# The bias of the last convolution taken off TensorE, statistics spread over other steps, and loops over samples unrolled, in a fused GroupNorm and axial attention kernel

## The edit

TensorE no longer multiplies a bias row into u, and the tiles, the setup and the VectorE form that used it are gone. In the first 15 samples u is finished with ScalarE's relu in steps 6, 8, ..., 24 and in 25, 26 and 27, and by two VectorE instructions in all other steps. The pieces of statistics keep to steps 6 to 23, but as 2, 2, 2, 2, 1 repeated three times and then 2, 2, 1, in place of fourteen 2s and four 1s. ScalarE and VectorE run all 16 samples as straight code; TensorE runs one loop of four steps over nearly all 512 steps. SyncE and GpSimd keep their loop over samples.

```diff
-MEASURED = [2] * 14 + [1] * 4
-FULL = [7, 9, 11, 13, 15, 17, 19]
-SCALAR = [6, 8, 10, 12, 14, 16, 18, 26, 29]
+MEASURED = [2, 2, 2, 2, 1] * 3 + [2, 2, 1]
+SCALAR = [6, 8, 10, 12, 14, 16, 18, 20, 22, 24, 25, 26, 27]
...
+        def unrolled(step, sample, last):
+
+            for i in range(-LEAD, 0):
+                step(i, i % 4, 0, i, 0)
+            for s in range(B):
+                sample(s, s % 2, (s + 1) // 2 + 1 if s < B - 1 else None)
+            for i in range(N, last + 1):
+                step(i, i % 4, 0, i - N, B)
...
                     for w in range(PAIR):
                         last = product(u_ps[:, w * H:(w + 1) * H],
-                                       ([(bias16[:, :], ones[:, :])] if biased else []) +
                                        [(values[par][:, w * HALVES + b, :], pT[par][:, half, w, :, b, :])
...
-            def sample(s, buf, loads):
-                base = s * PAIRS
...
-                static(0, 4)
-                if loads is None:
-                    loop(4, PAIRS - 4)
-                    static(PAIRS - 4, PAIRS)
-                else:
-
-                    static(4, 6)
-                    loop(6, 18, (0, 2))
-                    static(18, 20, (18,))
-                    loop(20, PAIRS)
-
-            samples(pe, lambda i, at, buf, p, s: step(i, at, False), sample, N + 1)
+
+            for i in range(-LEAD, 4):
+                step(i, i % 4)
+            with pe.Fori(4, N - 4, 4) as i:
+                for n in range(4):
+                    step(i + n, n)
+            for i in range(N - 4, N + 2):
+                step(i, i % 4)
...
-            samples(act, step, sample, N)
+            unrolled(step, sample, N)
...
                     wait(dve, u_in_psum, i - 2)
-                    if isinstance(p, int) and p in SCALAR and loads is not None:
+                    if loads is not None and p in SCALAR:
                         wait(dve, scalar_relu_done, s * len(SCALAR) + SCALAR.index(p) + 1)
-                        nc.vector.tensor_tensor(place, place, u_hw, ALU.add).then_inc(y_done, 1)
-                    elif isinstance(p, int) and p in FULL and loads is not None:
-                        nc.vector.scalar_tensor_tensor(place, u_hw, 0.0, place, ALU.max, ALU.add).then_inc(y_done, 1)
                     else:
                         nc.vector.tensor_scalar(u_ps[:, :], u_ps[:, :], b_raw[:, 3:4], 0.0,
                                                 ALU.add, ALU.max).then_inc(relu_done, 1)
                         wait(dve, relu_done, relus(i, p, s, loads))
-                        nc.vector.tensor_tensor(place, place, u_hw, ALU.add).then_inc(y_done, 1)
+                    nc.vector.tensor_tensor(place, place, u_hw, ALU.add).then_inc(y_done, 1)
...
-            samples(dve, step, sample, N + 2)
+            unrolled(step, sample, N + 2)
```

More of the change, by code:

```diff
@@ L100, in build @@
         bq_scaled = sb("bq_scaled", [C, 1])
-        b_row, b_hi, b_lo = sb("b_row", [33, C]), sb("b_hi", [33, C], F16), sb("b_lo", [33, C], F16)
-        bias16, ones = sb("bias16", [128, C], F16), sb("ones", [128, H], F16)
         pieces = sb("pieces", [C, PIECES, 6])
@@ L128, in build @@
         ident_done, wT_in_psum, wT_done = sem("ident_done"), sem("wT_in_psum"), sem("wT_done")
-        row_zero, row_in, bias_done = sem("row_zero"), sem("row_in"), sem("bias_done")
         half_done, bq_done = sem("half_done"), sem("bq_done")
@@ L249, in qkv_passes, with step @@
                 return [(wT_hi[:, m, :], hi), (wT_lo[:, m, :], hi), (wT_hi[:, m, :], lo)]
-            def step(i, at, biased):
+            def step(i, at):
                 par, nxt, after = at % 2, 1 - at % 2, (at + 1) % 4
@@ L300, in _ @@
             pe.wait_ge(wT_done, 3)
-            pe.wait_ge(bias_done, 6)
-            def sample(s, buf, loads):
-                base = s * PAIRS
[L306 to L313, removed]
-                static(0, 4)
-                if loads is None:
-                    loop(4, PAIRS - 4)
-                    static(PAIRS - 4, PAIRS)
-                else:
-                    static(4, 6)
-                    loop(6, 18, (0, 2))
-                    static(18, 20, (18,))
-                    loop(20, PAIRS)
-            samples(pe, lambda i, at, buf, p, s: step(i, at, False), sample, N + 1)
+            for i in range(-LEAD, 4):
[5 more added lines that the diff above has]
+                step(i, i % 4)
         @block.scalar
@@ L388, in _ @@
                 act.dma_start(b_raw[:, n:n + 1], b_dram.rearrange("(c a) -> c a", a=1)).then_inc(params_in, 16)
-            act.wait_ge(row_zero, 1)
-            for row in (0, 32):
-                act.dma_start(b_row[row:row + 1, :], bfc.rearrange("(a c) -> a c", a=1)).then_inc(row_in, 16)
             act.wait_ge(params_in, 8 * 16)
@@ L508, in relus @@
             def relus(i, p, s, loads):
[L510 to L514, removed]
+                passed = sum(n <= p for n in SCALAR) if loads is not None else 0
+                return i + 1 - BEHIND - min(s, B - 1) * len(SCALAR) - passed
             def step(i, at, buf, p, s, measured=(), loads=None, statistic=None):
@@ L585, in sample @@
                         step(base + p, p % 2, buf, p, s, [next(numbers) for _ in range(count)], loads, parts.get(p))
-            nc.vector.memset(b_row[:, :], 0.0).then_inc(row_zero, 1)
-            nc.vector.memset(ones[:, :], 1.0).then_inc(bias_done, 1)
-            nc.vector.memset(bias16[:, :], 0.0).then_inc(bias_done, 1)
             nc.vector.memset(minus_half[:, :], -0.5).then_inc(half_done, 1)
```

## The computation

```python
def _conv1x1_relu(x, w, b):
    y = jnp.einsum('oc,bchw->bohw', w, x) + b[None, :, None, None]
    return jax.nn.relu(y)
rep = _gn(x)
q = _conv1x1_relu(rep, wq, bq).transpose(0, 3, 2, 1)
k = _conv1x1_relu(rep, wk, bk).transpose(0, 3, 2, 1)
v = _conv1x1_relu(rep, wv, bv).transpose(0, 3, 2, 1)
attn = jnp.einsum('bwhc,bwgc->bwhg', q, k) / jnp.sqrt(C)
attn = jax.nn.softmax(attn, axis=-1)
out = jnp.einsum('bwhg,bwgc->bwhc', attn, v).transpose(0, 3, 2, 1)
return x + _conv1x1_relu(out, wfc, bfc)
```

## The kernel as it stood

| | before |
|---|---|
| time, median of 3 runs (lowest to highest) | 3130.59 us (3126.43 to 3131.38) |
| time of the profiled execution | 3126.57 us |
| its span | 3124.8 us |
| TensorE matmul busy | 3041.1 us (97%) |
| VectorE busy | 2722.8 us (87%) |
| ScalarE busy | 2801.5 us (90%) |
| GpSimd busy | 2786.3 us (89%) |
| mean granted TensorE clock | 0.996 of full speed |

### Profiler output for the unedited kernel

One profiled execution on the slowest core, in us unless ns is written; L12 is line 12 of the kernel. 1 busy time (PEld: TensorE's weight loads), 2 busy tenths in 40 slices (PEclk: granted clock), 3 DMA queues, 4 the chain that ended last, 5 costly groups with the idle time before them and its releaser, 6 DMA issues.

```text
span 3124.8 us, 72071 instructions
## 1 busy us (share of the span) xinstructions
PE 3041.1 (97%) x19158; PEld 2309.7 (74%) x19158; DVE 2722.8 (87%) x5112; ACT 2801.5 (90%) x6795; POOL 2786.3 (89%) x2599
## 2 busy tenths in 40 slices
PE   5999999999999999999999999999999999999996
PEld 3777777777777777777777777777777777777774
DVE  7988989889898998989989898898988989899885
ACT  5999999899998999989999899998999989999995
POOL 4999999898998999989999899998999999999995
PEclk9999999999999999999999999999999999999998
DMA  7449769497794968949688595985959769496665
GB/s 257 90 88 223 169 149 245 86 243 152 161 234 83 257 136 180 217 95 266 120 199 193 116 264 101 217 178 130 260 92 232 160 149 243 88 254 138 140 150 168
DMA packets 1156545, 540.64 MB, mean 173 GB/s; under 512 B 1090178, under 2 KB 1090692, under 8 KB 1156228
## 3 DMA queue, kind: packets, MB, share of 16 engines
q1 hardware_dynamic: 1155072, 537.03, 75.7%
q10 hardware_dynamic: 1156, 0.27, 0.0%
HBM read 134.48 MB, written 134.22 MB: 86 GB/s over the span
## 4 chain that ended last, share of the span: by engine, by line
PE 90%; issue 3%; DVE 2%; POOL 2%; ACT 2%; DMA 0%; SPq 0%; POOLq 0%; ACTq 0%; DVEq 0%
PE s_ps L260 27%; PE u_ps L244 20%; PE fv_ps L278 13%; PE v_ps L244 10%; PE k_ps L244 10%; PE q_ps L244 10%; ACT probs_w L365 1%; POOL p L414 1%; POOL probs_w L433 1%; DVE u_ps L535 0%; DVE pieces L462 0%; DMA x_sample<-in_x 0%; ACT q L371 0%; DVE fv_lo L555 0%; DVE k L544 0%
## 5 line engine op out<-in xcount | busy, mean ns | idle before, releaser
L414 POOL TENSOR_TENSOR p<-probs_w,p 128x512 f16<-128x512 f32 x1024 | 1172.6, 1161 | 127.7 <-ACT p L334 120.7
L433 POOL TENSOR_TENSOR probs_w<-probs_w,rsum_w 128x512 f32<-128x512 f32 x1024 | 1044.9, 1042 | 127.3 <-DVE rsum_w L506 121.8
L365 ACT ACTIVATE probs_w<-s_ps,negmax_w 128x256 f32<-128x256 f32 x2048 | 939.3, 472 | 58.5 <-DVE negmax_w L522 52.3
L260 PE MATMUL s_ps<-k,q 128*128 128x256 f32 x4096 | 971.6, 380 | 19.7 <-issue 14.1
L522 DVE TENSOR_REDUCE negmax_w<-s_ps 128x2 f32<-128x512 f32 x1024 | 705.5, 691 | 284.8 <-PE s_ps L260 281.4
L260 PEld LDWEIGHTS s_ps<-k,q 128*128 128x128 f32 x4096 | 738.3, 190 | 111.7 <-issue 15.6
L244 PE MATMUL u_ps<-pT,fv_hi 128*128 128x256 f16 x4096 | 765.8, 273 | 5.2 <-DMA pT<-p 3.0
L334 ACT ACTIVATE p<-probs_w 128x512 f16<-128x512 f32 x1024 | 630.0, 628 | 114.8 <-POOL probs_w L433 95.8
L428 POOL TENSOR_TENSOR x_lo<-xn,x_hi 128x512 f16<-128x512 f32 x512 | 595.5, 1163 | 7.5 <-ACT x_hi L358 7.3
L278 PEld LDWEIGHTS fv_ps<-wT,v 128*128 128x128 f32 x4096 | 537.7, 192 | 73.4
L244 PE MATMUL u_ps<-pT,fv_lo 128*128 128x256 f16 x2048 | 558.2, 273 | 0.0
(11 more groups left out here) (61 smaller groups left out, 3389.3 us busy)
## 6 DMA issues: line engine op xcount, KB each, us to landing
x_sample<-in_x SPq DMA_DIRECT2D x256, 512.0 KB, 4.8
out_x<-x_sample SPq DMA_DIRECT2D x256, 512.0 KB, 3.4
pT<-p SPq DMA_TRANSPOSE x1024, 3.2
w_raw<-in_L_conv_wq ACTq DMA_DIRECT2D x1, 64.0 KB, 4.3
w_raw<-in_L_conv_wk ACTq DMA_DIRECT2D x1, 64.0 KB, 5.5
w_raw<-in_L_conv_wv ACTq DMA_DIRECT2D x1, 64.0 KB, 7.4
w_raw<-in_L_conv_wfc ACTq DMA_DIRECT2D x1, 64.0 KB, 8.5
b_row<-in_L_conv_bfc ACTq DMA_DIRECT2D x2, 0.5 KB
```

Of the source, the lines that this page charges most:

```text
L260: last = nc.tensor.matmul(s_ps[w][:, a * H:(a + 1) * H], q32[:, w, a * 128:(a + 1) * 128], k32[:, w, :], start=True, stop=True)
L365: last = nc.scalar.activation(probs[par][w][:, a, :], s_ps[w][:, a * H:(a + 1) * H], ACT.Exp, bias=negmax[w][:, a:a + 1], accum_out=sums[w ...
L414: nc.gpsimd.tensor_tensor(p16[par][:, 1, w, :, :], probs[par][w][:, :, :], p16[par][:, 0, w, :, :], ALU.subtract).then_inc(p_lo_done, 1)
L433: nc.gpsimd.tensor_tensor(probs[par][w][:, :, :], probs[par][w][:, :, :], rsum[w][:, :].rearrange("p (a o) -> p a o", o=1).to_broadcast([1 ...
```

## Expected

TensorE was taken to set the pace where the change acts. 3130.6 - 23 (bias) - 14 (jump) = 3094 us, plus 3 us for late steps: 3097 us, 8 times in 10 within 3086 to 3113.

## Timing with the edit

The kernel now needs 1.4% less time.

| | before | after |
|---|---|---|
| time, median (lowest to highest) | 3130.99 us (3126.43 to 3133.06, 4 runs) | 3086.43 us (3085.19 to 3087.62, 4 runs) |
| ratio to before | | 0.986, 95% interval 0.9843 to 0.9877 |
| span of the profiled execution | 3124.8 us | 3084.0 us |
| TensorE matmul busy | 3041.1 us | 3016.4 us |
| VectorE busy | 2722.8 us | 2727.7 us |

The kernel is 44.6 us faster, 10.6 us more than the 34 us of gain that the forecast of 3097 us stood for; 3086.4 us lies at the very edge of its range of 3086 to 3113 us.

A forecast was written before the change was run, and what follows sets the result against it.

The forecast's parts named there:

- The bias term: In u_ps of 105 steps: dropping the bias product saves 0.22 us a step, 23 us, all on the path.
- The jump: TensorE's 14.1 us idle for issue ahead of s_ps, put down to the sample loop's far jump: another 14 us, less certain.
- The 3 us added for late steps: Added to the sum of 3094 us for late steps, though TensorE should hardly wait in the 18 steps with statistics.
- VectorE's load: In the 18 steps with statistics: VectorE busy 98.3 + 5 x 0.75 = 102.0 us, against TensorE's 105.7.
- five passes: In the 18 steps with statistics, five more relu passes fall to VectorE, at 750 ns each.
- The way to end slower: VectorE's 8.9 idle us can't be filled; five passes add 3.75 us to each of 15 stretches: about 3173 us; slower 0.08.

## Review

### Why the forecast had the direction right and the gain too small

The main cause: the kernel is paced by TensorE, which stands still almost nowhere, and the change took work and standstills from TensorE itself. In the traces its steps became 42.1 us shorter: 23.0 us from the bias, 17.2 us from the jumps of its loop over samples and 2.0 us in step 29 of each sample. With the bias off TensorE and the passes spread anew, but all loops in place, the kernel took 24.2 us less than before. Putting the three loops over samples back into the kernel after cost 18.8 us, and putting back TensorE's alone cost 20.7 us.

- **The bias term was right.** The forecast took 0.22 us off each of 105 steps, 23 us. The step starts in the two traces give 23.0 us for just these steps.
- **The jump was the right cause, but its price was too small.** The forecast took only the 14.1 us of idle time that the profile puts down to "issue". The steps at the six back edges lost 17.2 us in all: 14.1 idle, and some 3 us of restart. In the chain of waits the first eight s_ps matmuls (the scores) behind an edge took 1.97 us instead of 1.73, and at one edge the granted clock fell for the step behind it, which took 1.7 us more. The jumps of ScalarE and VectorE counted for nothing beside TensorE's: with all three loops put back the kernel took 3105.2 us, with TensorE's alone 3107.2. Without TensorE's, the two cost 6.5 us (3092.9 us): of over 2 us of standstill at each edge, about 1 us reached TensorE.
- **The 3 us added for late steps did not come.** No step of the 18 with statistics was late at all; they took 105.7 us, 18 times a plain step. VectorE's load in them was put at 102.0 us; it was 100.0. The forecast took five passes at their full 750 ns. The durations in the stretch did grow by 3.6 us, from 107.3 to 110.8, but the overlap of neighbouring instructions grew from 9.0 to 10.8 us, so busy time grew by 1.7 only. With u's relu taken from ScalarE altogether, VectorE's load was 103.8 us, and the kernel took 3089.7 us, some 3 us more than after.
- **What was not forecast:** step 29 of each sample became 0.13 us shorter, 2.0 us in all. It did so with the loops over samples put back too, so it comes with the new places of the relus and statistics. ScalarE's relu in step 29 is gone, and TensorE's waits for q fell from 5.6 us (17 times) to 2.0 us (3 times); that the one causes the other was not tried by itself.
- **What the steps leave.** The start and the end of the run became 1.3 us longer. The other 3.8 us between the 40.8 us of the traced spans and the 44.6 us of the medians are differences from one execution to the next.
- **The way to end slower did not come about.** It held that VectorE's idle time in the 18 steps is made of waits in a fixed order that no added pass can fill, about 3173 us. VectorE's idle time there went from 8.9 us to 5.7, and to 1.9 with no relu of u on ScalarE, with the stretch at 105.7 us both times.

What the jump waits for shows in the records of two things. TensorE's far branch has a record of 3.3 to 3.6 us at the six edges before, while the branch of its loop of four steps has one of 0.21 us in the kernel after and leaves no idle time. And the queue q8 for instructions moved these packets of 16 KB, in the kernel before and then after (packets, MB, share of the DMA engines):

```profile
q8 instruction: 91, 1.49, 0.2%
```

```profile
q8 instruction: 4, 0.07, 0.0%
```

It is TensorE's: there were 91 packets in each kernel with TensorE's loop over samples, and at most 4 in each one without. At each of the six edges before, one packet started 2.7 to 3.0 us ahead of TensorE's restart. It took 1.0 us at the three shorter standstills (2.17 to 2.28 us) and 1.25 to 1.32 us at the three longer ones (2.48 to 2.49 us). None of the other 85 overlaps a standstill of TensorE of more than 0.15 us.

The jump fits what the Trainium skill says of it (page "Runtime: NRT & Kernel Launch", section "Instruction fetch mechanics"): a taken branch to a target outside the pages of instructions that an engine holds has to fetch that page first. The traces agree with it: a packet of instructions was on its way in each of the six standstills.

### What to carry to other kernels

On the engine that sets the pace, a loop with a long body (64 steps) cost more than the idle time at its back edge, since the restart was slow as well; a loop of 4 steps over the same work had no such cost, so TensorE's code didn't have to be unrolled. Price the same jump on other engines by what reaches the pacing engine, which was about 1 us of over 2 here, and nothing while TensorE's own jump was in place. And before ruling out work moved to an engine with 90% load, look at its idle time in that very stretch. Here it took in every added pass, each at less busy time than its duration. Then look behind the stretch too: with all of u's relus on VectorE, some 0.3 us a sample was lost in the third step behind it.

### What the runs showed of the hardware that was not expected

A standstill of TensorE of some 2.5 us sometimes cost it its clock. The kernel before, at the second of its six edges (chain in order of time; then the busy time by stretch of the step behind this edge, and of the step behind the first edge):

```profile
991.34 2.49 issue
993.83 2.39 PE s_ps L260 x8
996.22 1.28 PE v_ps L244 x3
997.50 1.28 PE k_ps L244 x3
998.78 0.65 PE q_ps L244 x3
```

```profile
993.83:1001.46 7.63, 7.63 (x37) 5.07 (x38) 4.69 (x9) 5.34 (x14) 4.35 (x4) 0.78 0.38 73
611.17:617.10 5.93, 5.93 (x37) 4.53 (x38) 4.58 (x9) 5.19 (x13) 3.93 (x4) 1.00 0.48 94
```

The v and k products took 1.28 us each instead of 0.65, half speed, and then q was at full speed again; the granted clock of the step was 0.78 and 1.7 us were lost against the 5.93 us of the step behind the first edge. There, where TensorE had stood still for 2.48 us, the clock stayed at 1.00. The fall came at one edge of six with all loops back too, and at three of six with TensorE's loop alone put back. The length of the standstill alone does not decide it: with TensorE's loop alone the clock fell after 2.58, 2.68 and 2.97 us and stayed after 2.73 us. What decides it was not tried.
